# The prologue of a cross-attention and mixture-of-experts kernel, with its loads and its first work in another order

### What does this kernel compute?

```
lat = layer_norm(layernorm(x)) * lat_g + lat_b            # x: (2, 512, 256)
c   = layer_norm(ctx) * ctx_g + ctx_b                     # ctx: (2, 1024, 256)
q = lat @ Wq;  k, v = split(c @ Wkv)                      # 16 heads of 64
k = concat(k1 * cos - k2 * sin, k2 * cos + k1 * sin)      # rotary, per context row
p = softmax(clip(q k^T / 8, -11, 11));  x = x + (p v) @ Wo + bo
x = x + experts(layernorm(x))                             # top-1 of 8, capacity 128
```

### Which lines change?

- The key weights (`w_raw` 1) are the first load of their queue, with a semaphore of their own; the tables `cos` and `sin` come after them, in space of the probabilities and their sums, no longer in that of the keys. Batch 1's rows are issued once the query and value weights and batch 0's second context half have landed.
- GpSimd splits the key weights first, then widens the tables, then splits the other weights. The low parts of batch 0's turned rows (`low_turned`) are made by VectorE.
- The layer norm of batch 0 goes in three parts, each with a square root of its own: first context half, `x`, second context half.
- TensorE turns the first context half before the tables; the second half of the tables is turned after the first scores and values, in other places of `FILLS`. On ScalarE and VectorE the turned rows of the second context half and the tables' second half follow the first exponentials.
- The rotary products and sums are functions of their own, and for the first half VectorE makes low parts between them. Later square roots only get higher numbers; those lines are left out below.

```diff
-    FILLS = [("cos", 0), ("sin", 0), ("cos", 1), ("sin", 1),
-             ("k1", 0, 0), ("k2", 0, 0), ("q", 0, 0), ("q", 0, 1), ("v", 0, 0),
+    FILLS = [("cos", 0), ("sin", 0),
+             ("k1", 0, 0), ("k2", 0, 0), ("q", 0, 0), ("q", 0, 1), ("v", 0, 0), ("cos", 1), ("sin", 1),
              ("k1", 0, 1), ("k2", 0, 1), ("v", 0, 1), ("v", 0, 2), ("v", 0, 3),
...
         SLOTS = 3
+        probs_space = place()
         probs = [sb(f"probs{n}", [PART, 4, N]) for n in range(SLOTS)]
+        acc_space = place()
         psum_acc = sb("psum_acc", [PART, 4, N])
...
         x_n = [over("x_n0", [PART, NTB, DIM], attn_space + 8192), over("x_n1", [PART, NTB, DIM], attn_space + 12288)]
-        cs_nat = over("cs_nat", [PART, 2, ST, HALF], k_space)
-        cs_wide = over("cs_wide", [PART, 2, ST, 4, HALF], k_space + 2048)
+        cs_nat = over("cs_nat", [PART, 2, ST, HALF], probs_space + 2 * 8192)
+        cs_wide = over("cs_wide", [PART, 2, ST, 4, HALF], acc_space)
...
             load_ctx(0, 1)
+            sp.wait_ge(w_loaded, 32)
+            sp.wait_ge(ctx_loaded[0][1], 16)
             load_x(1)
...
                     pool.dma_start(lng[:, n, :], v.rearrange("(k p) -> p k", p=PART)).then_inc(consts_loaded, 16)
-            pool.dma_start(bo_b[:, :], bo.rearrange("(o n) -> o n", o=1).broadcast_to([PART, DIM])).then_inc(consts_loaded, 16)
-            pool.wait_ge(cs_loaded, 32)
-            for n in range(2):
-                nc.gpsimd.tensor_copy(cs_wide[:, n, :, :, :],
-                                      cs_nat[:, n, :, :].unsqueeze(2).broadcast_to([PART, ST, 4, HALF])).then_inc(cs_widened, 1)
+            pool.dma_start(bo_b[:, :], bo.rearrange("(o n) -> o n", o=1).broadcast_to([PART, DIM])).then_inc(bo_loaded, 16)
             def split_first(c):
...
-            def low_turned(g):
-                _, _, _, high, low, _ = turn_source(0, g)
-                pool.wait_ge(turned_high, g + 1)
-                nc.gpsimd.tensor_tensor(low, full[:, g % 2, :], high.bitcast(FP32), ALU.subtract).then_inc(turned_low, 1)
             def add_bias(n):
...
-            pool.wait_ge(w_loaded, 48)
+            pool.wait_ge(wk_loaded, 16)
             split_first(1)
-            low_turned(0)
-            low_turned(1)
+            pool.wait_ge(cs_loaded, 32)
+            for n in range(2):
+                nc.gpsimd.tensor_copy(cs_wide[:, n, :, :, :],
+                                      cs_nat[:, n, :, :].unsqueeze(2).broadcast_to([PART, ST, 4, HALF])).then_inc(cs_widened, 1)
+            pool.wait_ge(w_loaded, 32)
             split_first(0)
-            low_turned(2)
-            low_turned(3)
             split_first(2)
-            low_turned(4)
-            low_turned(5)
             nc.gpsimd.memset(ones_b[:, :], 1.0).then_inc(consts_made, 1)
...
             last.then_inc(consts_made, 1)
-            pool.wait_ge(consts_loaded, 80)
-            pool.wait_ge(dve_normed, 3)
+            pool.wait_ge(bo_loaded, 16)
+            pool.wait_ge(dve_normed, 2)
             add_bias(0)
...
                 for t in tiles:
-                    last = nc.scalar.activation(ctx_n[0][:, t, :], ctx_n[0][:, t, :], ACT.Identity, scale=rstd[:, t:t + 1],
-                                                bias=shift[:, t:t + 1])
+                    at = t + (NTB if t >= ST // 2 else 0)
+                    last = nc.scalar.activation(ctx_n[0][:, t, :], ctx_n[0][:, t, :], ACT.Identity, scale=rstd[:, at:at + 1],
+                                                bias=shift[:, at:at + 1])
                 last.then_inc(act_normed, 1)
...
+            act.dma_start(w_raw[:, 1, :, :], Wkv_v[:, :, 0, 0:QW]).then_inc(wk_loaded, 16)
             act.dma_start(cs_nat[:, 0, :, :], cos_v).then_inc(cs_loaded, 16)
             act.dma_start(cs_nat[:, 1, :, :], sin_v).then_inc(cs_loaded, 16)
-            act.dma_start(w_raw[:, 1, :, :], Wkv_v[:, :, 0, 0:QW]).then_inc(w_loaded, 16)
             act.dma_start(w_raw[:, 0, :, :], Wq_v[:, :, 0:QW]).then_inc(w_loaded, 16)
             act.dma_start(w_raw[:, 2, :, :], Wkv_v[:, :, 1, 0:QW]).then_inc(w_loaded, 16)
-            roots(1, slice(0, ST))
+            roots(1, slice(0, ST // 2))
+            normalise_ctx((2, 3), 1)
+            act.wait_ge(consts_loaded, 64)
+            scale_turned(0, 0)
+            scale_turned(0, 1)
+            roots(2, slice(ST // 2, ST))
             copy_table(cosT, "cos", 0)
-            normalise_ctx((2, 3), 1)
-            act.wait_ge(consts_loaded, 80)
             copy_table(sinT, "sin", 0)
-            for g in range(4):
-                scale_turned(0, g)
-            copy_table(cosT, "cos", 1)
-            copy_table(sinT, "sin", 1)
-            roots(2, slice(ST, GR))
+            scale_turned(0, 2)
+            scale_turned(0, 3)
+            roots(3, slice(ST, GR))
+            copy_q(0, 0)
+            copy_q(0, 1)
             normalise_ctx((6, 7), 2)
-            for f in range(2):
-                copy_q(0, f)
-            for g in range(4, TURNS):
-                scale_turned(0, g)
-            copy_v(0, 0)
...
                     if u == 0:
+                        if j == 0:
+                            copy_v(0, 0)
+                            for g in range(4, TURNS):
+                                scale_turned(0, g)
+                            copy_table(cosT, "cos", 1)
+                            copy_table(sinT, "sin", 1)
                         if j == 1:
...
-            def low_turned(g):
-                _, _, _, high, low, _ = turn_source(1, g)
-                i = TURNS + g
+            def low_turned(n, g):
+                _, _, _, high, low, _ = turn_source(n, g)
+                i = n * TURNS + g
                 dve.wait_ge(turned_high, i + 1)
...
             def rope(w, h):
+                rope_products(w, h, "k1")
+                rope_products(w, h, "k2")
+                rope_sums(w, h)
+            def rope_products(w, h, half):
                 cols = slice(h * BANK, (h + 1) * BANK)
-                a = wait_filled(dve, "k1", w, h)
-                nc.vector.tensor_tensor(rope_t[:, 0, :], a, cosT[:, cols], ALU.mult)
-                nc.vector.tensor_tensor(rope_t[:, 1, :], a, sinT[:, cols], ALU.mult).then_inc(empties(("k1", w, h)), 1)
-                c = wait_filled(dve, "k2", w, h)
-                nc.vector.tensor_tensor(rope_t[:, 2, :], c, sinT[:, cols], ALU.mult)
-                nc.vector.tensor_tensor(rope_t[:, 3, :], c, cosT[:, cols], ALU.mult).then_inc(empties(("k2", w, h)), 1)
+                at = 0 if half == "k1" else 2
+                src = wait_filled(dve, half, w, h)
+                nc.vector.tensor_tensor(rope_t[:, at, :], src, (cosT if half == "k1" else sinT)[:, cols], ALU.mult)
+                nc.vector.tensor_tensor(rope_t[:, at + 1, :], src, (sinT if half == "k1" else cosT)[:, cols],
+                                        ALU.mult).then_inc(empties((half, w, h)), 1)
+            def rope_sums(w, h):
+                cols = slice(h * BANK, (h + 1) * BANK)
                 wait_emptied(dve, "k1", w, h)
...
             ctx_stats(0, 0, 0)
-            x_stats(0, ST // 2)
-            then(add_eps(slice(0, ST // 2)))
-            add_eps_twice(slice(ST // 2, ST)).then_inc(var_ready, 1)
-            inverse_std(slice(0, ST), 1)
+            add_eps(slice(0, ST // 2)).then_inc(var_ready, 1)
+            inverse_std(slice(0, ST // 2), 1)
             make_shift(slice(0, ST // 2))
             normalise_ctx(0, (0, 1), 0)
+            x_stats(0, ST // 2)
+            add_eps_twice(slice(ST // 2, ST)).then_inc(var_ready, 1)
+            low_turned(0, 0)
+            inverse_std(slice(ST // 2, ST), 2)
             normalise_x(0, ST // 2)
+            low_turned(0, 1)
             ctx_stats(0, 1, ST)
             add_eps(slice(ST, GR)).then_inc(var_ready, 1)
-            inverse_std(slice(ST, GR), 2)
-            dve.wait_ge(act_normed, 1)
-            for t in (6, 7):
-                nc.vector.tensor_copy(rstd[:, t:t + 1], rstd[:, ST + t - 4:ST + t - 3])
-            then(nc.vector.scalar_tensor_tensor(out=shift[:, ST:GR], in0=mv[:, ST:GR, 0], scalar=-1.0, in1=rstd[:, ST:GR],
-                                                op0=ALU.mult, op1=ALU.mult))
-            nc.vector.tensor_copy(shift[:, 4:8], shift[:, ST:GR]).then_inc(shift_made, 1)
+            low_turned(0, 2)
+            wait_emptied(dve, "cos", 0)
+            wait_emptied(dve, "sin", 0)
+            rope_products(0, 0, "k1")
+            low_turned(0, 3)
+            rope_products(0, 0, "k2")
+            rope_sums(0, 0)
+            inverse_std(slice(ST, GR), 3)
+            make_shift(slice(ST, GR))
             normalise_ctx(0, (4, 5), ST)
-            rope(0, 0)
...
                     clip(u, j)
+                    if u == 0 and j == 0:
+                        for g in range(4, TURNS):
+                            low_turned(0, g)
                     if u == 0 and j == 1:
+                        wait_emptied(dve, "cos", 1)
```

(34 more changed lines are left out.)

### Where does the old version spend its time?

How to read it: one execution, slowest core, us unless ns; L and a number is a source line. 1 busy time by engine, 2 the same in 40 slices (tenths; PEclk the granted TensorE clock), 3 DMA queues, 4 the chain that set the end, 5 groups by cost and what they waited for, 6 DMA issues and landing times.

```text
span 524.3 us, 7115 instructions
## 1 busy us (share of the span) xinstructions
PE 482.9 (92%) x2796; PEld 265.2 (51%) x2796; DVE 378.1 (72%) x570; ACT 216.8 (41%) x286; POOL 30.4 (6%) x45
## 2 busy tenths in 40 slices
PE   2578999999889999999969999998999999989987
PEld 1454545454435444553433646543555344767765
DVE  4345778779976996797567744997599599349745
ACT  2553543535454476436423343256543565010300
POOL 4641000000050000000000000000000000000000
PEclk9898999999999999999998999999999999999978
DMA  8220100030003002200050002000102010010100
GB/s 242 89 63 0 61 1 1 2 99 3 1 2 100 2 1 83 101 1 2 13 170 0 1 0 88 16 0 3 38 5 80 2 42 1 0 43 0 41 15 26
DMA packets 18400, 18.82 MB, mean 36 GB/s; under 512 B 4248, under 2 KB 15776, under 8 KB 18368
## 3 DMA queue, kind: packets, MB, share of 16 engines
q1 hardware_dynamic: 17088, 17.19, 10.1%
q10 hardware_dynamic: 1104, 1.05, 0.6%
q0 software_dynamic: 176, 0.14, 0.3%
HBM read 17.19 MB, written 1.11 MB: 35 GB/s over the span
## 4 chain that ended last, share of the span: by engine, by line
PE 69%; DVE 12%; DMA 7%; ACT 5%; issue 4%; SPq 2%; POOL 1%; ACTq 0%; DVEq 0%
PE psum L954 23%; PE psum L1027 19%; PE psum L1042 17%; DMA w_raw<-in_L_xattn_Wkv_dram 5%; PE psum L1059 3%; ACT probs L449 3%; DVE psum_acc L684 2%; PE psum L1068 2%; DVE probs L670 2%; PE psum L1051 2%; SPq L272 1%; DMA rden_scratch<-rden_t 1%; PE psum L1113 1%; DVE attn_T L698 1%; PE psum L1122 1%
## 5 line engine op out<-in xcount | busy, mean ns | idle before, releaser
L449 ACT ACTIVATE probs<-psum 128x1024 f32<-128x1024 f32 x128 | 124.0, 1021 | 114.3 <-PE psum L1027 114.2
L1027 PE MATMUL psum<-queries,keys 32*128 32x512 f32 x1024 | 131.6, 627 | 10.4 <-ACT probs L449 10.4
L1042 PE MATMUL psum<-probs,v 128*64 128x512 f32 x512 | 124.9, 608 | 4.9 <-DVE probs L670 4.9
L670 DVE TENSOR_SCALAR probs<-probs 128x1024 f32<-128x1024 f32 x128 | 86.0, 692 | 60.1 <-ACT probs L449 59.3
L684 DVE TENSOR_TENSOR psum_acc<-psum_acc,probs 128x2048 f32<-128x2048 f32 x48 | 109.9, 2290 | 1.1
L1042 PEld LDWEIGHTS psum<-probs,v 128*64 128x64 f32 x512 | 31.5, 137 | 91.8 <-issue 87.9
L1027 PEld LDWEIGHTS psum<-queries,keys 32*128 32x128 f32 x1024 | 47.7, 187 | 57.3 <-issue 40.9
L954 PE MATMUL psum<-w_h,ctxT_h 128*128 128x256 f32 x128 | 38.5, 301 | 0.0
L954 PE MATMUL psum<-w_l,ctxT_h 128*128 128x256 f32 x128 | 36.1, 282 | 0.0
L954 PE MATMUL psum<-w_h,ctxT_l 128*128 128x256 f32 x128 | 36.0, 281 | 0.0
L419 ACT COPY v<-psum 128x512 f32<-128x512 f32 x32 | 18.8, 586 | 40.2 <-PE psum L954 40.2
(11 more groups left out here) (126 smaller groups left out, 534.6 us busy)
## 6 DMA issues: line engine op xcount, KB each, us to landing
rden_b<-rden_scratch SPq DMA_DIRECT2D x32, 128.0 KB, 2.9
w_raw<-in_L_xattn_Wkv_dram SPq DMA_DIRECT2D x14, 256.0 KB, 3.6
ctx_n<-in_ctx_dram SPq DMA_DIRECT2D x4, 512.0 KB, 11.4
W_nat<-in_L_ffn_W_dram SPq DMA_DIRECT2D x2, 1024.0 KB, 6.6
w_raw<-in_L_xattn_Wq_dram SPq DMA_DIRECT2D x7, 256.0 KB, 3.3
x_sb<-in_x_dram SPq DMA_DIRECT2D x2, 512.0 KB, 9.9
wo_sb<-in_L_xattn_Wo_dram SPq DMA_DIRECT2D x1, 1024.0 KB, 5.1
w_raw<-in_L_xattn_Wkv_dram ACTq DMA_DIRECT2D x2, 256.0 KB, 12.3
```

What stands on the lines that cost most here:

```text
L449: nc.scalar.activation(probs[c % SLOTS][:, 2 * i:2 * i + 2, :], psum[:, 2 * i:2 * i + 2, :], ACT.Exp, scale=SCALE).then_inc(exp_done, 1)
L670: nc.vector.tensor_scalar(chunk, chunk, E_MIN, E_MAX, ALU.max, ALU.min).then_inc(clipped, 1)
L1027: last = nc.tensor.matmul(psum[:, h, :], keys[u % 2][head_rows(h), f, j * PART:(j + 1) * PART], queries[u % 2][head_rows(h), f, :], start= ...
L1042: last = nc.tensor.matmul(psum[64 * h:64 * h + 64, 4 + i, :], v_sb[u % 2][:, j, (2 * i + h) * DHEAD:(2 * i + h + 1) * DHEAD], probs[c % SL ...
```

### How long did it take before?

| what | value |
|---|---|
| time, median of 3 runs | 523.42 us (522.54 to 526.0) |
| the profiled execution's own time | 526.07 us |
| its span in the profile | 524.3 us |
| TensorE (PE) busy | 482.9 us, 92% of the span |
| VectorE (DVE) / ScalarE (ACT) / GpSimd (POOL) busy | 378.1 / 216.8 / 30.4 us |
| mean granted clock of TensorE | 0.976 of full speed |
| chain that ended last, by engine | PE 69%, DVE 12%, DMA 7%, ACT 5%, issue 4% |
| loads at the start, size and time to landing | `ctx_n` 4 x 512 KB, 11.4 us; `x_sb` 2 x 512 KB, 9.9 us; key and value weights 2 x 256 KB, 12.3 us; `cs_nat` 128 KB each, 4.9 and 6.3 us |

### What happened to the run time?

New time over old: 0.9947, so faster.

| | before | after |
|---|---|---|
| median | 523.46 us (520.62 to 526.0, 15 runs) | 521.24 us (518.05 to 524.14, 15 runs) |
| profiled execution, its own time | 526.07 us | 521.41 us |
| its span | 524.3 us | 519.6 us |

The ratio is 0.9947, with a 95% interval from 0.9927 to 0.9967: the change makes the kernel 0.53% faster, 2.8 us of 523.46 (2.2 us by the medians; the ratio is not the quotient of the two medians).

The account below looks back on a forecast made before the run. TensorE was taken to bound the kernel from 46 us on. Some 4.4 us gained at the second exponentials, with TensorE's clock adding up to 2 us or taking about 1, summed to 4.8 us off: 518.6 us, range 516.2 to 521.8.

Parts of the forecast that it names:

- the rest of the span: Work behind the point where TensorE becomes full: forecast as unchanged.
- TensorE bounds the kernel from 46 us on: From 46 us TensorE is busy 13.98 of 14.00 us; the change is worth only what brings that point forward.
- The key projection at about 18.3 us, 5 us earlier: Prologue: key projection, before at 23.56 us, starts about 18.3 us; key weights' split ends near 9 us, row path last.
- The first scores gain only about 3 us: Prologue: queries' low parts queue on VectorE between key statistics and rotary products, leaving the first scores about 3 us earlier.
- a new gap ahead of the queries: TensorE's clock before 46 us: a new idle gap before the queries may take about 1 us.
- The second half's turns and tables move behind the first exponentials: First exponentials start near 34 us; moved work holds the second pair, before at 44.87, until about 40.5 us: 4.4 us gained.
- The way to the other side: VectorE, carrying all low parts in order, delays keys and queries so much that TensorE fills no earlier: 524 us.
- a wait of 13.95 us for the key weights: Start of the chain before the change: a 13.95 us wait for key weights behind batch 1's rows, then GpSimd.

### Why was the prediction right, and where it was off?

The forecast was 518.6 us, 4.8 us faster, with a range from 516.2 to 521.8; measured were 521.24 us against 523.46, ratio 0.9947. The direction and the range held; the gain is about half of the forecast (2.2 us by the medians, 2.8 by the ratio). That the time fell inside the range is in part luck: it lies 0.56 us from its upper end, and of the steps behind it two came out far from their size, as the points below show.

**Main cause: the prologue reaches the point earlier from which TensorE has work without a gap, and TensorE carries that lead to the end.** With everything behind the first unit cut away the kernel before took 102.41 us and the changed one 98.95 us, 3.5 us less. With the wait in unit 4 (for weights queued behind a 1 MB load; its length differed between executions) removed from both whole kernels, they took 519.06 and 515.52 us, 3.54 us apart. Of the rest of the span the forecast said that it is unchanged. In the profiles of this last pair it nearly is up to the last exponentials: the lead is 2.82 us at the start of unit 1 and 2.23 us there. Another 1.2 us arise behind them, where the same work took 81.2 and 80.0 us with TensorE granted 0.80 and 0.89 in the last stretch; no line of the change is about it, and whether it is chance stays open.

**"TensorE bounds the kernel from 46 us on."** Right. In the changed kernel it is busy 8.87 of 9.00 us already from 37 us on. Moving the turns of x ahead of the key projection brought unit 1's first exponentials to 85.01 us, from 91.11, 90.60 and 88.26 us in three executions with the changed prologue, 5.0 us earlier on average. The whole time came down by 5.1 us by the ratios to the kernel before (0.9947 and 0.9850 of 523.46): what is won before that point is won at the end.

**"The key projection at about 18.3 us, 5 us earlier."** Only 3.2 us earlier: 20.37 us against 23.56. The term that was too small is VectorE's layer norm. Four operations on 128x4 values on the chain took 1.04, 0.60, 0.53 and 1.11 us where they take about 0.17 us alone, 2.6 us too many. Each of them began while GpSimd was splitting weights and ended as GpSimd's operation did. The kernel before shows the same: its 128x4 product at 24.58 us took 1.20 us beside a GpSimd subtraction. The forecast named the operations of this path, but no stall between them. "SBUF — State Buffer" of the Trainium skill, section "Who interferes with whom", says that VectorE and GpSimd share a port pair, and that where both need it, whichever issues first holds it for the whole instruction; the end times here (8.62 against 8.60 us) agree.

**"The first scores gain only about 3 us."** Wrong: they started at 37.13 us in the first profile, 3.4 us later than before (33.69), and at 34.29 us in the best of the other executions with the same prologue. The turns of x stand behind the key projection on TensorE, so the queries' scaling and low parts begin only when that ends, and TensorE waits 3.70 us for them. It is then granted 0.50 of full clock, and the query projection takes 5.47 us where it took 3.02. The forecast named a new gap ahead of the queries and priced its clock at about 1 us; the clock cost 2.45 us, and the 3.70 us of the gap come on top. With the turns of x moved ahead of the key projection and nothing else changed, gap and lower clock go, the first scores start at 30.95 us, just where the forecast had them, and the kernel takes 515.28 us (0.9850 of the kernel before).

**"The second half's turns and tables move behind the first exponentials."** Right, and it saved the change here. Before, 3.55 us passed between the end of the first scores (33.69 + 2.00 = 35.69) and the first exponentials (39.24), in which the values were projected and copied and ScalarE loaded its table (1.28 us); after, they follow the scores at once (37.13 + 2.00 = 39.13, exponentials at 39.19). The idle time of 3.92 us in which TensorE waited for them is gone, and the second scores take 2.00 us at full clock, not 3.59. But with the scores late, the second exponentials start at 45.13 us, not at the forecast 40.5; with the turns of x ahead of the key projection they start at 39.22 us.

**The way to the other side**, that VectorE with all the low parts delays everything until nothing is won, was close in one execution: 0.33 us of lead. It is not the usual case: both kernels cut behind the first unit are 3.5 us apart. How far an execution comes depends on the clock in the two projections: the query projection took 5.47 us at 0.50 in one, 4.41 us at 0.64 in another with the same prologue, whose lead was 2.82 us, and the key projection 5.46 and 4.70 us. "TensorE: Matmul & The Clock Gate" of the Trainium skill, in Part 1, says that the warm-up of one kernel differs from run to run; these two executions agree.

**The loads, the first half of the change, do not carry the gain alone.** With their new order only, the kernel took 525.41 us beside 524.33 (ratio 1.0047): the tables came later, GpSimd still took them first, and the key projection started at 24.64 us. And what the forecast reads as a wait of 13.95 us for the key weights is the load of the value weights, the last of three weight loads on that queue. The key weights, issued at 1.66 us, landed after 10.6 us, at 12.3 us; GpSimd counted all three loads with one semaphore and began at 17.00 us. In the changed kernel they have a semaphore of their own, landed after 5.9 us, and GpSimd began at 6.65 us. So of these 10.35 us the shared semaphore accounts for 4.7, and only the rest for the later landing; no run changed the semaphore alone.

What stays open: the whole kernels are 2.2 us apart by their medians and the pair without unit 4's wait 3.54 us. The interval of the ratio (1.7 to 3.8 us of 523.46) holds both, so whether unit 4's wait swallows part of the lead is not decided. That VectorE's stalls set the key projection's start was read from the overlaps, and no run was made without them; nor was the new order of the engines run without the new loads.

### What carries over to other kernels?

Before putting a price on moved work, look at what each engine's fixed order makes it wait for: here two turns of rows, placed behind a projection that did not need them, cost about 5 us (515.28 us without, 0.9850 against 0.9947 of the kernel before), more than the whole change won. An idle stretch of TensorE can cost itself and a lower clock behind it, so price both from rows (3.70 us and 2.45 us here; behind the 2.85 us idle in unit 4 the clock stayed full). And two profiles of kernels with a wait of varying length can show the gain in the wrong place: compare start times of the same instruction along the run, and time the changed stage by itself.

### What was not expected of the hardware?

TensorE's clock column reads 1.00 in a stretch that clearly ran at the lower level. Engines by stretch of the changed kernel, key projection and query projection:

```profile
20.40:25.80 5.40, 5.40 (x13) 4.18 (x14) 1.75 (x9) 0.00 (x0) 2.47 (x4) 1.00 0.41 130
30.80:36.30 5.50, 5.46 (x12) 3.77 (x12) 3.90 (x12) 0.59 (x2) 0.00 (x0) 0.50 0.01 1
```

Both do twelve products of the same size in about 5.46 us, and both rows of products start every 0.43 us (0.23 us in the query projection before); only the second shows 0.50. So the first, too, ran at the level of 1.2 GHz. In this trace the column reads 1.00 throughout up to 29 us, and there the spacing of like products is the better witness.

The four short VectorE operations of the layer norm that ran into GpSimd's splitting of weights were not slowed in proportion but held until its instruction ended: 0.17 us became up to 1.11 us. Not every operation was held: the reciprocal at 15.43 us took its 0.18 us inside GpSimd's operation of 14.63 to 16.21 us, and the statistics (1.40 us for four) took as long beside GpSimd's table copies as without them.
